# The discretised step dt of a Mamba layer is kept in its PSUM bank, and its product with u moves from GpSimd to VectorE

## The chip, the cores and the metric

The kernel runs on one core of one Trainium2 chip. The metric is the device time of one launch in microseconds (us); the number compared is the median of several runs. A profiled execution is one more run of the same program, with every instruction recorded.

## What is computed

Four graph layers over 4096 nodes with 128 features, each followed by a residual sum and a layer norm. The fourth is the one that matters here: one adjacency product, a ReLU, a norm, and a Mamba block over the 4096 rows, of which this is the core (cut):

```
xz = h @ w_in
xc, z = (xz[:, :D_INNER], xz[:, D_INNER:])
u = jax.nn.silu(xconv)
dbc = u @ w_xp
dt = jax.nn.softplus(dbc[:, :DT_RANK] @ w_dt + b_dt)
dA = jnp.exp(dt[:, :, None] * A[None])
dBu = dt[:, :, None] * B[:, None, :] * u[:, :, None]
hst = dAt * hst + dBut
y = ys + u * D_skip
return (y * jax.nn.silu(z)) @ w_out
```

D_INNER is 256 (two halves of 128 partitions, h = 0 and 1), D_STATE is 16.

## The kernel before

The first 620 us or so are the first three layers and the start of the fourth; the change does not touch them. The rest, `fast_mamba`, works on 8 chunks (c or k, 0 to 7) of 512 rows. Each chunk has 16 turns, one for each state n, so that turn t = 16 c + n, and t runs from 0 to 127. Each engine has its own program in a fixed, hand-written order; semaphores alone tie them together. A turn has two halves, and for each half:

- **ScalarE** writes the decay exp(dt * A_n) into a PSUM bank (`act_main`, L1713). Four banks serve for this, two for each half, taken in turn, so a decay may be written only when the one of two turns earlier is no longer needed. It then copies the last column of the state for the next chunk (`act_keep`, L1695, semaphore `kept`).
- **GpSimd** writes the input term dtu * B_n into SBUF (`pool_main`, L1755), where dtu = dt * u is made once for a chunk.
- **VectorE** runs the scan over the 512 rows (`dve_scan`, L1802), with decay and input term.
- The product with C_n is VectorE's in eight turns of a chunk (`dve_product`, L1809) and GpSimd's in the other eight, n = 1, 3, 4, 6, 8, 10, 11 and 13 (L1763). GpSimd makes it two turns later, and waits for `kept` of that turn before it.
- **TensorE** adds the products up over n by an identity matmul (L1601). At a new chunk the first sum waits for VectorE's gate of the last chunk (`dve_gate`, L1816 and L1819), which in turn needs the last sum. In chunks 0 to 4 TensorE also does the adjacency product of chunk c + 3 (L697), in pieces between the sums.

Beside this, spread over the turns by three tables of steps, chunk c + 1 is prepared: its norm, its projections, u, and then dt. The last steps of dt are these. At n = 11 ScalarE takes relu, |x| and exp(-|x|). At n = 12 it writes a rounded helper into the decay bank of the next turn, and VectorE corrects it (step "a", L1783). At n = 13 ScalarE takes the logarithm into the decay bank of turn 14 (L1684), which needs another activation table than the exp of the decays, so the table is loaded and loaded back (ACT_TABLE_LOAD). VectorE then does step "bc": for each half it adds relu to that bank in place (L1789) and subtracts the rest into SBUF, which is dt (L1791). The decay of turn 14 goes into the same banks, so ScalarE waits in `act_main` for both halves of dt. GpSimd makes dtu at n = 15 (`pool_dtu`, L1739). The B and C rows come over SyncE's DMA queue, each broadcast to 128 partitions; the store that feeds them (`bc_out`) is issued at n = 11.

Of the kernel before, what the change touches and what calls it, by code (L numbers as in the profile page):

```python
# [62 lines left out]
def build(nc, x, adj, W0, b0, Hv, W2, B2, gcn_w, gcn_b, ln_g, ln_b, w_in, conv_w, conv_b, w_xp,  # L63
          w_dt, b_dt, A_log, D_skip, w_out, out):
    with ExitStack() as ctx:
# [1048 lines left out]
        def transposed(G, count, what):  # L1114
# [3 lines left out]
            with nc.Block() as block:  # L1118
# [28 lines left out]
                def _(pe):  # L1147
# [25 lines left out]
        names = ("ax_ps ax_sb h_ps h_rdy hvar hrstd hn hT_ps hT_sb xz_ps xz_sb conv_rdy carried u_rdy dbc_ps "  # L1173
                 "dtr_rdy bc_rdy dt_ps sp_abs sp_exp sp_ln dt_rdy dtu_rdy b_ps b_rdy c_ps cs_rdy dA_rdy dBu_rdy scanned kept "
                 "prod_v prod_p summed yz_rdy o_ps o_read ovar orstd o_rdy o_out osb_free A_rdy "
                 "cw_in wk_rdy stage_rdy bc_out sp_p sp_a zs_rdy hpow opow lnc_rdy").split()
        m = {n: sem("m_" + n) for n in names}
        b_in = [sem(f"m_b_in{i}") for i in range(BUFS)]
        c_in = [sem(f"m_c_in{i}") for i in range(BUFS)]
# [284 lines left out]
        def fast_mamba(m):  # L1464
# [15 lines left out]
            def own(k):  # L1480
                v = region(k + 1 if k + 1 < NC else 2)
                return dict(u=v[0:2], dt=v[2:4], zs=v[4:6], dtu=v[6:8], nr=[v[6], nr1], stage=v[7])
# [133 lines left out]
            def act_prep(act, k, step):  # L1616
# [62 lines left out]
                else:  # L1679
                    for h in range(NH):  # L1680
                        act.wait_ge(m["sp_a"], NH * k + h + 1)
                        if k:
                            free(act, (k - 1) * S + SP_LN + 1, h)
                        nc.scalar.activation(sp_bank(k, SP_LN, h)[:, :], ev[h], ACT.Ln, bias=1.0)\  # L1684
                            .then_inc(m["sp_ln"], 1)

            def act_keep(act, t, h):

                if is_pool(t):
                    w = w_pairs[pair(t)][h]  # L1690
                    act.wait_ge(m["scanned"], NH * t + h + 1)
                else:
                    w = decay(t, h)
                    act.wait_ge(m["prod_v"], done_v(t) - NH + h + 1)
                nc.scalar.copy(state[:, h, t % S:t % S + 1], w[:, CH - 1:CH]).then_inc(m["kept"], 1)  # L1695
# [5 lines left out]
            def act_main(act, t):  # L1701
                c, n = t // S, t % S
                if n == 0:
                    act.wait_ge(m["dt_rdy"], NH * c + NH)
                k = c + 1
                if n == SP_P + 1 and k < NC:
                    act.wait_ge(m["sp_a"], NH * k + NH)
                if n == SP_LN + 1 and k < NC:
                    act.wait_ge(m["dt_rdy"], NH * k + NH)
                for h in range(NH):  # L1710
                    if t >= 2:
                        free(act, t, h)
                    nc.scalar.activation(decay(t, h)[:, :], own(c)["dt"][h], ACT.Exp, scale=Aneg[:, h, n:n + 1])\  # L1713
                        .then_inc(m["dA_rdy"], 1)
# [8 lines left out]
            def pool_norm(pool, k, mv4, nb, i, ready, powered, done):  # L1723
# [5 lines left out]
                nc.gpsimd.tensor_tensor(mst[:, i + 1, :], mst[:, i, :], neg_half[:, 0:4], ALU.pow).then_inc(powered, 1)  # L1729
                pool.wait_ge(powered, 3 * k + 3)  # L1730
                nc.gpsimd.tensor_tensor(nb[:, :], nb[:, :], mst[:, i + 1, :], ALU.mult).then_inc(done, 1)

            def pool_dtu(pool, k):
                o = own(k)
                for h in range(NH):
                    pool.wait_ge(m["dt_rdy"], NH * k + h + 1)
                    if h == 1:
                        pool.wait_ge(m["bc_out"], 16 * (k + 1))
                    nc.gpsimd.tensor_tensor(o["dtu"][h], o["dt"][h], o["u"][h], ALU.mult).then_inc(m["dtu_rdy"], 1)  # L1739

            def pool_main(pool, t):
                c, n = t // S, t % S
# [32 lines left out]
            def dve_prep(dve, seq, k, step):  # L1775
                o = own(k)
                if step == "stats":
                    dve.wait_ge(m["h_rdy"], k + 1)
                    bn_of(seq, hbuf, 0, mvs, m["hvar"])
                elif step == "a":  # L1780
                    for h in range(NH):
                        dve.wait_ge(m["sp_p"], NH * k + h + 1)
                        nc.vector.scalar_tensor_tensor(out=o["nr"][h], in0=sp_bank(k, SP_P, h)[:, :], scalar=1.0, in1=ev[h],  # L1783
                                                       op0=ALU.subtract, op1=ALU.subtract).then_inc(m["sp_a"], 1)
                else:
                    for h in range(NH):
                        dve.wait_ge(m["sp_ln"], NH * k + h + 1)
                        b = sp_bank(k, SP_LN, h)[:, :]
                        seq(nc.vector.tensor_tensor(b, b, o["dt"][h], ALU.add))  # L1789
                        dve.wait_ge(m["sp_a"], NH * k + h + 1)  # L1790
                        nc.vector.tensor_tensor(o["dt"][h], b, o["nr"][h], ALU.subtract)\  # L1791
                            .then_inc(m["dt_rdy"], 1)

            def dve_scan(dve, t):
                n = t % S
# [35 lines left out]
            with nc.Block() as block:  # L1831
# [78 lines left out]
                def _(act):  # L1910
# [6 lines left out]
                    act_prep(act, 1, "ax")  # L1917
                    for step in ("z0", "z1", "x0", "silu", "stage", "dt0", "dt1", "exp", "p", "ln"):
                        act_prep(act, 0, step)
                    act_prep(act, 2, "ax")  # L1920
                    for k, step in [s for t in range(-4, 0) for s in steps(ACT_STEPS, t)]:
                        act_prep(act, k, step)
# [16 lines left out]
                def _(pool):  # L1939
# [1 line left out]
                    nc.gpsimd.memset(lnc[:, 1, :], -1.0).then_inc(m["lnc_rdy"], 1)  # L1941
                    pool.wait_ge(m["lnc_rdy"], 2)
                    pool_norm(pool, 0, mvs, hnb, 0, m["hvar"], m["hpow"], m["hrstd"])
                    pool_dtu(pool, 0)
                    for t in range(TN):
                        c, n = t // S, t % S
                        pool_main(pool, t)
                        if n == 0 and c + 1 < NC:
                            pool_norm(pool, c + 1, mvs, hnb, 0, m["hvar"], m["hpow"], m["hrstd"])
                        if n == 15 and c + 1 < NC:  # L1950
                            pool_dtu(pool, c + 1)
                        if n == 14 and c:
                            pool_norm(pool, c - 1, omv4, onb, 2, m["ovar"], m["opow"], m["orstd"])
                    pool_norm(pool, NC - 1, omv4, onb, 2, m["ovar"], m["opow"], m["orstd"])
# [88 lines left out]
```

## Time and profile before

| | us |
|---|---|
| median of 3 runs | 1211.57 |
| lowest and highest | 1211.02, 1212.73 |
| the profiled execution | 1209.5 |
| its span, first to last instruction | 1207.6 |

| engine | busy us | share of the span |
|---|---|---|
| TensorE (PE) | 1029.9 | 85% |
| VectorE (DVE) | 820.6 | 68% |
| ScalarE (ACT) | 590.5 | 49% |
| GpSimd (POOL) | 555.4 | 46% |

GpSimd's share misleads: all its large work lies in the last 580 us, where it is busy for 513 us. The part to read is therefore from 620 us on, chunk by chunk, and the places where one chunk passes to the next.

### The profile page before, as it was taken

The page shows a single profiled execution, that of the slowest core. Times are in us where ns is not written, and L with a number is a line of the kernel's source. Part 1 is how long each engine was busy: PE and PEld are TensorE (multiplying, and loading weights), DVE is VectorE, ACT ScalarE, POOL GpSimd, SP SyncE. Part 2 cuts the span into 40 slices and gives each one's busy share as a digit, 9 for nine tenths or more (in the row PEclk, how much of TensorE's full clock was granted, in tenths as well). Part 3 has the DMA queues.
Part 4 walks back from the last instruction along what each step waited for, and adds up shares of the span by engine and source line. Part 5 has one row for each costly group of instructions (what it writes and reads, how often), then busy time and mean ns, then how long its engine had stood idle before and what let it go on. Part 6 is the DMA issues. An engine that isn't in the chain of part 4 may idle for free.

```text
span 1207.6 us, 14505 instructions
## 1 busy us (share of the span) xinstructions
PE 1029.9 (85%) x4822; PEld 519.0 (43%) x4822; DVE 820.6 (68%) x1389; ACT 590.5 (49%) x1204; POOL 555.4 (46%) x550
## 2 busy tenths in 40 slices
PE   4777789999966999999979989898998988787673
PEld 3444455554433555554434334343443433333231
DVE  5788989960635644442036896987969779998983
ACT  3667778840323110111255755555655567667541
POOL 0000000000210000000027899897988979999992
PEclk9886789999987999999999999899998999888787
DMA  8778889920000000000022334332433434344330
GB/s 281 224 231 280 295 288 313 314 91 1 1 0 9 1 1 1 1 1 18 1 63 92 137 114 137 117 122 90 139 121 109 137 100 141 124 135 153 132 130 29
DMA packets 64383, 141.18 MB, mean 117 GB/s; under 512 B 8744, under 2 KB 13616, under 8 KB 64304
## 3 DMA queue, kind: packets, MB, share of 16 engines
q1 hardware_dynamic: 64304, 140.22, 35.0%
q8 instruction: 39, 0.64, 0.2%
q14 instruction: 40, 0.33, 0.1%
HBM read 137.57 MB, written 2.62 MB: 116 GB/s over the span
## 4 chain that ended last, share of the span: by engine, by line
PE 23%; issue 10%; DVE 9%; POOL 8%; ACT 2%; POOLq 0%; DVEq 0%; ACTq 0%
PE bank L1601 10%; PE bank L697 7%; POOL z L1755 4%; PE bank L1571 3%; DVE bank L1802 2%; POOL z L1763 1%; DVE bn L1768 1%; POOL big L1755 1%; DVE z L1809 1%; DVE z L1802 1%; POOL big L1763 1%; PE bank L1586 1%; ACT bank L1713 1%; PE bank L1565 1%; PE bank L1577 1%
## 5 line engine op out<-in xcount | busy, mean ns | idle before, releaser
L1755 POOL TENSOR_TENSOR z<-big 128x512 f32<-128x512 f32 x184 | 229.2, 1273 | 14.7 <-PE bank L1601 14.2
L1601 PE MATMUL bank<-z,ident 128*128 128x512 f32 x368 | 193.6, 660 | 49.2 <-DVE z L1809 42.6
L729 PE MATMUL bank<-z,big 128*128 128x388 bf16 x1024 | 171.1, 329 | 18.3 <-DVE z L798 18.3
L1713 ACT ACTIVATE bank<-big,alog 128x512 f32<-128x512 f32 x256 | 166.3, 684 | 38.8 <-DVE big L1791 24.1
L697 PE MATMUL bank<-big,z 128*128 128x512 fp8e4 x768 | 183.1, 385 | 1.4 <-PEq L705 1.0
L437 PE MATMUL bank<-big,z 128*128 128x512 fp8e4 x672 | 162.6, 388 | 0.1
L514 ACT ACTIVATE z<-z 128x1024 f32<-128x1024 uint32 x128 | 134.7, 1054 | 40.8 <-DVE q_mem L554 40.6
L1802 DVE TENSOR_TENSOR_SCAN bank<-bank,state,z 128x512 f32<-128x512 f32 x94 | 116.5, 1280 | 37.2 <-ACT bank L1713 14.8
L729 PEld LDWEIGHTS bank<-z,big 128*128 128x128 fp8e4 x1024 | 99.6, 97 | 89.6 <-DVE z L798 18.5
L1601 PEld LDWEIGHTS bank<-z,ident 128*128 128x128 f32 x368 | 74.3, 208 | 141.1 <-DVE z L1809 65.8
L625 DVE CAST big<-bank 128x1024 fp8e4<-128x1024 bf16 x96 | 117.2, 1221 | 24.8 <-PE bank L461 23.6
L1802 DVE TENSOR_TENSOR_SCAN z<-bank,state,z 128x512 f32<-128x512 f32 x90 | 110.4, 1268 | 28.3 <-ACT bank L1713 21.5
L697 PEld LDWEIGHTS bank<-big,z 128*128 128x128 bf16 x768 | 74.9, 99 | 115.6 <-issue 44.6
L461 PE MATMUL bank<-ident_bf,q_mem 128*128 128x128 bf16 x1024 | 90.2, 240 | 39.9 <-DVE q_mem L554 39.3
L1763 POOL TENSOR_TENSOR z<-z,big 128x512 f32<-128x512 f32 x90 | 112.5, 1273 | 12.6 <-ACT state L1695 12.6
L362 POOL TENSOR_TENSOR dinv<-deg,neg_half 128x4 f32<-128x4 f32 x8 | 10.8, 1344 | 208.1 <-DVE deg L590 208.1
L461 PEld LDWEIGHTS bank<-ident_bf,q_mem 128*128 128x128 bf16 x1024 | 73.4, 109 | 73.8 <-DVE q_mem L554 56.9
L1601 PE MATMUL bank<-big,ident 128*128 128x512 f32 x144 | 76.7, 660 | 21.2 <-DVE big L1809 18.0
L437 PEld LDWEIGHTS bank<-big,z 128*128 128x128 bf16 x672 | 64.1, 100 | 64.8 <-issue 4.5
L1755 POOL TENSOR_TENSOR big<-big 128x512 f32<-128x512 f32 x72 | 89.9, 1274 | 1.1 <-PE bank L1601 1.0
L720 POOL TENSOR_TENSOR st_b<-miss,neg_half 128x4 f32<-128x4 f32 x8 | 8.1, 1015 | 170.8 <-DVE miss L839 170.8
L554 DVE TENSOR_SCALAR q_mem<-z 128x1024 bf16<-128x1024 f32 x128 | 85.5, 685 | 1.2 <-DMA z<-in_adj_dram 0.9
(205 smaller groups left out, 1263.2 us busy)
## 6 DMA issues: line engine op xcount, KB each, us to landing
z<-in_adj_dram SPq DMA_DIRECT2D x128, 512.0 KB, 4.8
big<-bc_rows SPq DMA_DIRECT2D x256, 256.0 KB, 3.5
out_dram<-q_mem SPq DMA_DIRECT2D x8, 256.0 KB, 2.5
z<-in_L_gnn_conv_w_dram SPq DMA_DIRECT2D x1, 512.0 KB, 3.6
bc_rows<-big SPq DMA_DIRECT2D x8, 64.0 KB, 2.7
win<-in_L_gnn_w_in_dram SPq DMA_DIRECT2D x1, 256.0 KB, 2.6
wout<-in_L_gnn_w_out_dram SPq DMA_DIRECT2D x1, 128.0 KB
big<-in_L_gnn_W_dram SPq DMA_DIRECT2D x1, 64.0 KB, 1.8
```

What stands on the lines that cost most here:

```text
L437: last = nc.tensor.matmul(acc(k)[:, :], z, at8[:, 4 * k:4 * k + 4, jb, :], start=(jb == 0 and part == 0), stop=(jb == T - 1 and part == 2))
L461: last = nc.tensor.transpose(bank[p % 2][:, :].bitcast(BF16)[:, b * P:(b + 1) * P], q01[:, p % 2, b * P:(b + 1) * P], ident_bf[:, :])
L514: nc.scalar.activation(a, a.bitcast(U32), ACT.Copy, scale=2.0 ** -23, accum_out=miss[:, p:p + 1]).then_inc(bits_sum, 1)
L554: nc.vector.tensor_scalar(q01[:, p % 2, :], a, 1.0, None, ALU.is_equal).then_inc(q_rdy, 1)
L625: nc.vector.tensor_copy(big[:, p * PW:(p + 1) * PW], bank[p % 2][:, :].bitcast(BF16), saturate=False)\
L697: last = nc.tensor.matmul(l3_bank(k)[:, :], z1[:, jb, part * D:(part + 1) * D], at8[:, 4 * k:4 * k + 4, jb, :], start=(i == 0), stop=(i == ...
L729: last = nc.tensor.matmul(bank[r % 8][:, 0:ZW], at8[:, r, jb, :], z2[:, jb, 0:ZW], start=(jb == 0), stop=(jb == T - 1))
L1601: nc.tensor.matmul(Y[h][:, :], ident[:, :], w_pairs[pair(t)][h], start=first_of_chunk(t), stop=last_of_chunk(t)).then_inc(m["summed"], 1)
L1713: nc.scalar.activation(decay(t, h)[:, :], own(c)["dt"][h], ACT.Exp, scale=Aneg[:, h, n:n + 1])\
L1755: nc.gpsimd.tensor_tensor(w_pairs[pair(t)][h], own(c)["dtu"][h], bs[t % BUFS], ALU.mult)\
L1763: nc.gpsimd.tensor_tensor(w, w, cs_[s % BUFS], ALU.mult).then_inc(m["prod_p"], 1)
L1802: nc.vector.tensor_tensor_scan(w if is_pool(t) else dA, dA, w, state[:, h, n:n + 1], ALU.mult, ALU.add)\
```

## The change

VectorE's subtraction now leaves dt in the PSUM bank, in place. VectorE then multiplies the bank by u into dtu, both halves, in the same step (n = 13), and ScalarE copies the bank to SBUF after that, half by half (`act_dt`), ahead of the decay of turn 14. The copy of a half waits for the product of that half, so that the two engines do not read one bank at once. `pool_dtu` is gone, in all chunks and before the first one. The wait for `bc_out`, needed since half 1 of dtu takes the space of the stored rows, goes with the product to VectorE.

```
+            def act_dt(act, k):
+
+                for h in range(NH):
+                    act.wait_ge(m["dtu_rdy"], NH * k + h + 1)
+                    nc.scalar.copy(own(k)["dt"][h], sp_bank(k, SP_LN, h)[:, :]).then_inc(m["dt_rdy"], 1)
...
                 if n == SP_LN + 1 and k < NC:
+                    act_dt(act, k)
                     act.wait_ge(m["dt_rdy"], NH * k + NH)
...
-            def pool_dtu(pool, k):
-                o = own(k)
-                for h in range(NH):
-                    pool.wait_ge(m["dt_rdy"], NH * k + h + 1)
-                    if h == 1:
-                        pool.wait_ge(m["bc_out"], 16 * (k + 1))
-                    nc.gpsimd.tensor_tensor(o["dtu"][h], o["dt"][h], o["u"][h], ALU.mult).then_inc(m["dtu_rdy"], 1)
...
-                        nc.vector.tensor_tensor(o["dt"][h], b, o["nr"][h], ALU.subtract)\
-                            .then_inc(m["dt_rdy"], 1)
+                        nc.vector.tensor_tensor(b, b, o["nr"][h], ALU.subtract).then_inc(m["sp_b"], 1)
+                    for h in range(NH):
+                        dve.wait_ge(m["sp_b"], NH * k + h + 1)
+                        if h == 1:
+                            dve.wait_ge(m["bc_out"], 16 * (k + 1))
+                        nc.vector.tensor_tensor(o["dtu"][h], sp_bank(k, SP_LN, h)[:, :], o["u"][h], ALU.mult)\
+                            .then_inc(m["dtu_rdy"], 1)
...
                     for step in ("z0", "z1", "x0", "silu", "stage", "dt0", "dt1", "exp", "p", "ln"):
                         act_prep(act, 0, step)
+                    act_dt(act, 0)
                     act_prep(act, 2, "ax")
...
                         if n == 0 and c + 1 < NC:
                             pool_norm(pool, c + 1, mvs, hnb, 0, m["hvar"], m["hpow"], m["hrstd"])
-                        if n == 15 and c + 1 < NC:
-                            pool_dtu(pool, c + 1)
```

The order on VectorE from the scan of turn 13 to the scan of turn 14, at the end of chunk 3. Names are the memories: "bank" is PSUM, "big" and "z" are SBUF. Before:

```order
878 L1802 SCALAR_TENSOR_TENSOR z<-bank,state,z 128x512 x2
879 L1789 TENSOR_TENSOR bank<-bank,big 128x512
880 L1791 TENSOR_TENSOR big<-bank,big 128x512
881 L1789 TENSOR_TENSOR bank<-bank,big 128x512
882 L1791 TENSOR_TENSOR big<-bank,z 128x512
883 L1802 SCALAR_TENSOR_TENSOR bank<-bank,state,big 128x512 x2
```

After:

```order
882 L1806 SCALAR_TENSOR_TENSOR z<-bank,state,z 128x512 x2
883 L1788 TENSOR_TENSOR bank<-bank,big 128x512
884 L1790 TENSOR_TENSOR bank<-bank,big 128x512
885 L1788 TENSOR_TENSOR bank<-bank,big 128x512
886 L1790 TENSOR_TENSOR bank<-bank,z 128x512
887 L1795 TENSOR_TENSOR big<-bank,big 128x512 x2
888 L1806 SCALAR_TENSOR_TENSOR bank<-bank,state,big 128x512 x2
```

The subtraction (L1790 now) writes the bank and no longer SBUF, and the two products L1795 stand between it and the scan.

The order on ScalarE at the end of chunk 1, from the logarithm (L1684) to the relu of a later chunk's h (L1627). Before:

```order
283 L1684 ACTIVATE bank<-z 128x512
284 L1684 ACTIVATE bank<-q_mem 128x512
285 L1713 ACT_TABLE_LOAD
286 L1713 ACTIVATE bank<-big,alog 128x512 x2
287 L1695 COPY state<-z 128x1 x2
288 L1627 ACTIVATE z<-bank 128x512
```

After:

```order
285 L1684 ACTIVATE bank<-z 128x512
286 L1684 ACTIVATE bank<-q_mem 128x512
287 L1691 COPY big<-bank 128x512 x2
288 L1720 ACT_TABLE_LOAD
289 L1720 ACTIVATE bank<-big,alog 128x512 x2
290 L1701 COPY state<-z 128x1 x2
291 L1627 ACTIVATE z<-bank 128x512
```

The two copies (L1691) stand ahead of the load of the exp's table, which stood right behind the logarithm.

GpSimd loses one row at each change of chunk; this is the one from chunk 1 to 2. Before, with its products of turns 15 and 13 ahead and those of the next chunk's turn 0 behind:

```order
140 L1755 TENSOR_TENSOR z<-big 128x512 x2
141 L1763 TENSOR_TENSOR z<-z,big 128x512 x2
142 L1739 TENSOR_TENSOR big<-big 128x512 x2
143 L1755 TENSOR_TENSOR big<-big 128x512 x2
```

After:

```order
138 L1754 TENSOR_TENSOR z<-big 128x512 x2
139 L1762 TENSOR_TENSOR z<-z,big 128x512 x2
140 L1754 TENSOR_TENSOR big<-big 128x512 x2
```

The row L1739 is gone and nothing else has moved there.

## Rows read from the trace of the kernel before

**Rows 1.** Windows: stretch, length, busy us (instructions) by engine, granted clock, DMA.
```profile
core 0: us, PE busy (x) PEld busy (x) DVE busy (x) ACT busy (x) POOL busy (x), PEclk, DMA share, GB/s
920.00:994.00 74.00, 68.64 (x220) 30.61 (x219) 58.76 (x76) 44.12 (x99) 64.73 (x59) 0.96 0.37 119
1058.60:1123.50 64.90, 51.71 (x114) 21.12 (x112) 59.18 (x71) 45.13 (x101) 64.47 (x59) 0.87 0.40 134
```

**Rows 2.** Timeline of VectorE, chunk 2 to 3: start, us, operation, idle before and its releaser.
```profile
838.41 0.69 DVE L1791 TENSOR_TENSOR big<-bank,big 128x512 f32<-128x512 f32 x1
839.02 0.69 DVE L1789 TENSOR_TENSOR bank<-bank,big 128x512 f32<-128x512 f32 x1
839.74 0.69 DVE L1791 TENSOR_TENSOR big<-bank,z 128x512 f32<-128x512 f32 x1
841.19 2.47 DVE L1802 TENSOR_TENSOR_SCAN bank<-bank,state,z 128x512 f32<-128x512 f32 x2 [0.76 <-ACT bank L1713]
```

**Rows 3.** Timeline of ScalarE in chunk 2 and at its end.
```profile
804.40 1.15 ACT L1657 ACTIVATE big<-big 128x512 f32<-128x512 f32 x2
805.57 1.28 ACT L1713 ACT_TABLE_LOAD   x1
806.86 1.30 ACT L1713 ACTIVATE bank<-big,alog 128x512 f32<-128x512 f32 x2
...
835.35 1.28 ACT L1713 ACT_TABLE_LOAD   x1
840.47 1.30 ACT L1713 ACTIVATE bank<-big,alog 128x512 f32<-128x512 f32 x2 [3.83 <-DVE big L1791]
...
846.97 0.59 ACT L1622 COPY big<-bank 128x512 f32<-128x512 f32 x1
```

**Rows 4.** Timeline of TensorE at three changes of chunk, 0 to 1, 1 to 2, 2 to 3.
```profile
697.96 1.99 PE L1601 MATMUL bank<-z,ident 128*128 128x512 f32 x4 [2.54 <-DVE z L1809]
...
710.05 1.98 PE L1601 MATMUL bank<-z,ident 128*128 128x512 f32 x4
...
772.30 3.78 PE L1601 MATMUL bank<-z,ident 128*128 128x512 f32 x4 [4.99 <-DVE z L1809]
...
784.08 1.13 PE L1601 MATMUL bank<-big,ident 128*128 128x512 f32 x2 [0.37 <-DVE big L1819]
...
846.33 3.57 PE L1601 MATMUL bank<-z,ident 128*128 128x512 f32 x4 [5.00 <-DVE z L1809]
...
856.84 1.98 PE L1601 MATMUL bank<-z,ident 128*128 128x512 f32 x4 [0.37 <-DVE big L1819]
```

**Rows 5.** Timeline at the start of chunk 0, ScalarE's relu of h and TensorE's transpose.
```profile
626.10 0.60 ACT L1627 ACTIVATE z<-bank 128x512 f32<-128x512 f32 x1 [1.85 <-DVE big L1791]
...
633.33 1.11 PE L1557 MATMUL bank<-ident,z 128*128 128x128 f32 x4 [7.55 <-ACT z L1631]
```

**Rows 6.** Timeline of GpSimd at the changes of chunk 2 to 3, 4 to 5, 5 to 6, 6 to 7.
```profile
844.47 2.48 POOL L1739 TENSOR_TENSOR big<-big 128x512 f32<-128x512 f32 x2
...
1005.33 2.48 POOL L1763 TENSOR_TENSOR big<-big 128x512 f32<-128x512 f32 x2
...
1053.61 2.49 POOL L1763 TENSOR_TENSOR big<-big 128x512 f32<-128x512 f32 x2
...
1070.17 2.49 POOL L1763 TENSOR_TENSOR z<-z,big 128x512 f32<-128x512 f32 x2
...
1133.30 2.48 POOL L1763 TENSOR_TENSOR z<-z,big 128x512 f32<-128x512 f32 x2
```

**Rows 7.** Timeline of ScalarE, the state copies that the last four rows of rows 6 wait for.
```profile
1004.75 0.19 ACT L1695 COPY state<-big 128x1 f32<-128x1 f32 x1 [1.88 <-DVE big L1802]
...
1052.57 0.27 ACT L1695 COPY state<-big 128x1 f32<-128x1 f32 x2
...
1069.83 0.19 ACT L1695 COPY state<-z 128x1 f32<-128x1 f32 x1 [0.83 <-DVE z L1802]
...
1132.54 0.19 ACT L1695 COPY state<-z 128x1 f32<-128x1 f32 x1 [2.60 <-DVE z L1802]
```

**Rows 8.** Timeline of VectorE, the scan of turn 112 (first of chunk 7).
```profile
1124.85 2.51 DVE L1802 TENSOR_TENSOR_SCAN bank<-bank,state,z 128x512 f32<-128x512 f32 x2 [0.75 <-issue]
```

More of the change, by code:

```diff
@@ L1175, in build @@
                  "prod_v prod_p summed yz_rdy o_ps o_read ovar orstd o_rdy o_out osb_free A_rdy "
-                 "cw_in wk_rdy stage_rdy bc_out sp_p sp_a zs_rdy hpow opow lnc_rdy").split()
+                 "cw_in wk_rdy stage_rdy bc_out sp_p sp_a sp_b zs_rdy hpow opow lnc_rdy").split()
         m = {n: sem("m_" + n) for n in names}
@@ L1943, in _ @@
                     pool_norm(pool, 0, mvs, hnb, 0, m["hvar"], m["hpow"], m["hrstd"])
-                    pool_dtu(pool, 0)
                     for t in range(TN):
```

## Prediction

> **What bounds the kernel now.** I read the windows of single chunks first. In chunks 5 to 7 GpSimd is full: 64.47 of 64.90 us [rows 1]. In chunks 1 to 4 a chunk takes 74 us and no engine is full: GpSimd has 64.73 and TensorE 68.64. The timeline shows why. Such a chunk is one ring of two pieces. From the gate on TensorE works without a pause to the last projection of dt; then a chain between ScalarE and VectorE makes dt, and TensorE stands still for 5.00 us until the product of turn 14 comes [rows 4]. That product stands behind the scan of turn 14, which waits for its decay, which waits for both halves of dt [rows 2, 3]. So GpSimd sets the pace of the last three chunks only, and the making of dt lies on the path of the first five. The change shortens GpSimd's list and lengthens that chain.
>
> **What GpSimd loses.** Eight pairs of 2.48 us [rows 6], 2.5 with the handover. It can come back only where GpSimd's list is the path, that is in chunks 5 to 7, and there only as far as GpSimd does not then wait for something else.
>
> **What the chain gains.** I follow the change from chunk 2 to 3. The last subtraction starts at 839.74, as before; that it now writes PSUM costs nothing, since L1789, which does so, takes 0.69 like L1791 [rows 2]. The two products of u follow at VectorE's pitch, 839.02 - 838.41 = 0.61 us, and last 0.69 as the other operations with one input in PSUM: the second starts at 840.96 and ends at 841.65. The copy of half 1 waits for it. A copy from PSUM takes 0.59 [rows 3], so it ends at 842.26; the copy of half 0 runs beside the second product and costs nothing. Then comes what the diff does not show. Before, the load of the exp's table stood at 835.35, right behind the logarithm, inside ScalarE's wait of 3.83 us, and was hidden. Now the copies stand ahead of it in ScalarE's list, and the load behind them, with no wait left to hide it. Where a load follows work directly, it starts as that ends (805.55 to 805.57) and the next exp starts 1.29 later, at 806.86 [rows 3]. So the decay starts at 842.28 + 1.29 = 843.57 and the scan 0.72 behind it, as before, at 844.29 in place of 841.19. **The chain grows by 3.10 us**: 1.2 for the products, 0.6 for a copy, 1.3 for the load.
>
> The Trainium skill gives another price for the load: "ScalarE: Activation LUTs", section "What ACT_TABLE_LOAD costs", has about 1283 ns and then a drain of about 1380 ns for every switch. The trace agrees with the first and shows no second: the exp starts at once. By the page the chain would grow by 4.5.
>
> **Where the 3.10 falls.**
>
> Chunk 0. The products take VectorE 1.2 and the copies another 0.6; then the copy of ax, some 0.5, and only then the relu of chunk 1's h, which was at 626.10. That is 2.2 later. It is the start of a chain through GpSimd's norm to TensorE, which stands for 7.55 us before it [rows 5]. On GpSimd that norm queues behind the products that waited for dtu, and those come earlier. So the cost lies between 0 and 2.2; I take **1.2**.
>
> Chunk 0 to 1. Here TensorE stands only 2.54 us and comes back at 1.99 us for four matmul rows; after 5 us it comes back at 3.78 and 3.57 [rows 4], which is the lower of the two clocks (1.2 against 2.4 GHz). With 3.10 more it stands 5.64 and will be slow too. From its return to the first sum of the next chunk it takes 784.08 - 772.30 = 11.78 us in one chunk and 10.51 in another. From 701.06 that gives 711.6 to 712.8 against 710.05: +1.5 to +2.8, I take **2.2**. The rest of the 3.10 is what the pair taken off GpSimd gives back.
>
> Chunks 1 to 2, 2 to 3, 3 to 4. TensorE waits for the chain before, and the gate lets it go after; nothing in the ring has slack, as the wait of 0.37 us for the gate shows [rows 4]. All of it counts: **3 x 3.10 = 9.3**.
>
> Chunks 4 to 7. Now GpSimd's list is the path, and I ask how soon it would wait. It takes the product of turn n = 1 of a new chunk only when ScalarE has kept that turn's state. In chunk 5 the state is there at 1004.94 and GpSimd comes at 1005.33: slack 0.39. In chunk 6 it is 1070.02 and 1070.17: slack 0.15. In chunk 7, 1132.73 and 1133.30: 0.57 [rows 6, 7]. So VectorE's scans are already nearly as late as GpSimd, and what is taken off GpSimd between them only makes it wait there. Chunk 5 becomes 3.10 - 0.39 = 2.71 later. VectorE idles behind GpSimd within a chunk and so starts the next chain with that lag: 2.71 + 3.10 = 5.81. At turn 93 GpSimd has 0.77 of slack (1052.84 to 1053.61), is 5.04 late, gets 2.5 back, and then meets the late state of turn 97: 5.81 - 0.15 = 5.66. Last chunk: 5.66 + 3.10 = 8.76, less the 0.75 that VectorE idled before the scan of turn 112 [rows 8], less 0.57: **7.4**. From there GpSimd has no pause to the end and keeps it.
>
> Costed at nothing: the wait for the store `bc_out` comes some 5 us earlier than before, but that store is issued two turns before; SyncE's loads wait for GpSimd and VectorE as before. If it were late, VectorE would stand and everything with it.
>
> Sum: 1.2 + 2.2 + 9.3 + 7.4 = 20.1 us. The span of 1207.6 becomes 1227.7, the profiled execution 1209.5 becomes 1229.6, and the median 1211.57, which lies 2.1 above that execution, becomes **1231.7**.
>
> **The rivals.**
>
> 1. The load of the table does not come to lie on the path, because ScalarE's fetch runs ahead of the copies. For it: the load has no semaphore of its own. Against it: its start sits at the end of the work ahead [rows 3]. The chain then grows by 1.81. Chunk 0 keeps its 1.2; the first change gives +0.2 to +1.5, so 0.9; the next three 3 x 1.81 = 5.4; the last three 3 x 1.81 less the same slacks (0.39 + 0.15 + 0.75 + 0.57 = 1.86), so 3.6. Together 11.1: 1222.7.
>
> 2. GpSimd is the bound and gets relief, the other side. With the chain unchanged, GpSimd wins until it meets the kept states: 0.39, then 0.54, then 0.54 + 0.75 + 0.57 = 1.9 us, and at most a pair of 2.5 at the change from chunk 0 to 1: 1207.2. This decides only while the chain grows by less than those slacks, 0.15 to 0.77 us a chunk; two products alone are 1.2. The same mechanism taken by sums alone, as if each instruction lay on the path (16 x 1.24 less 16 x 0.61 = 10 us), gives 1201.5. The Trainium skill speaks for that one: "GPSIMD Engine Reference", section "Performance versus the Vector engine", holds that elementwise work belongs on VectorE, about twice as fast. The trace agrees on the speed, not on the place.
>
> 3. A switch of table has a tail: the exp behind the load starts later than the load's own row says, by as much again, 1.28 us [rows 3]. Seven changes at 1.28 are 9.0 more: 1240.7. Against it: the load ends at 806.85 and the exp starts at 806.86. The page named above speaks for this one, with its drain.
>
> 4. A longer pause of TensorE keeps its lower clock longer. Of four changes two already take 11.78 and so pay fully; the other two could go from 10.51 to 11.78: 2.5 more, 1234, inside the forecast's own range.
>
> That the change does not do what it says can be left out: the order shows the products, the copies and the load where I cost them.
>
> **How the numbers follow.** Forecast and rival 4 (1227 to 1237): 0.70. Rival 1 (1220 to 1226): 0.12. Rival 3 (1238 to 1244): 0.06. Rival 2: 0.07. An unforeseen balance within 0.2% (2.4 us, about what a measurement of this kernel can tell from no change): 0.05. So slower 0.88, same 0.05, faster 0.07. The range takes in the forecast, nearly all of rival 1 and a part of rival 3: 1221 to 1240.
>
> **What would show it.** In the profile of the changed kernel, VectorE's idle time before the scan of turn 14 grows from 0.76 to about 2.65 us; ScalarE shows copy, load, exp without gaps; TensorE's pause at the end of chunks 1 to 4 grows from 5.0 to about 8.1; GpSimd waits for kept states in chunks 5 to 7, where it had no pause; a chunk of the 74 us kind takes 77. I am wrong if the load runs beside the copies or ahead of them, if TensorE's pause stays near 5 (then something else hides the chain), or if GpSimd has no pauses in the last chunks.

## The result, and the profile after

| | before, us | after, us |
|---|---|---|
| median of 4 runs each | 1211.62 | 1228.14 |
| lowest and highest | 1211.02, 1212.73 | 1226.83, 1228.71 |
| the profiled execution, its span | 1209.5, 1207.6 | 1228.7, 1226.1 |

The ratio is 1.0134, 95% interval 1.0097 to 1.0171: the change makes the kernel 16.5 us slower. Forecast was 20.1 us slower, 1231.7, in a range of 1221 to 1240.

Busy times of the page after (engine, busy us, share of the span, instructions):

```profile
PE 1033.3 (84%) x4822; PEld 520.3 (42%) x4822; DVE 829.7 (68%) x1405; ACT 600.2 (49%) x1220; POOL 535.3 (44%) x534
```

GpSimd lost the 20 us of its sixteen products, VectorE and ScalarE gained 9 and 10. By sums that is a gain for the engine that is fullest late in the kernel. The end is set elsewhere, at the change from chunk to chunk. VectorE at the change from chunk 2 to 3, which answers to [rows 2]:

```profile
846.91 0.70 DVE L1790 TENSOR_TENSOR bank<-bank,z 128x512 f32<-128x512 f32 x1
847.52 1.28 DVE L1795 TENSOR_TENSOR big<-bank,big 128x512 f32<-128x512 f32 x2
851.46 2.47 DVE L1806 TENSOR_TENSOR_SCAN bank<-bank,state,z 128x512 f32<-128x512 f32 x2 [2.66 <-ACT bank L1720]
```

ScalarE in the same place, as [rows 3]:

```profile
848.24 1.18 ACT L1691 COPY big<-bank 128x512 f32<-128x512 f32 x2 [5.72 <-DVE big L1795]
849.44 1.28 ACT L1720 ACT_TABLE_LOAD   x1
850.74 1.30 ACT L1720 ACTIVATE bank<-big,alog 128x512 f32<-128x512 f32 x2
```

Two products, then a copy, then the load of the table, then the decay, one behind the other without a gap. From the start of the last subtraction to the scan it takes 851.46 - 846.91 = 4.55 us, before 841.19 - 839.74 = 1.45: 3.10 more, and VectorE's idle time ahead of the scan is 2.66 where it was 0.76.

TensorE at the changes of chunk 0 to 1, 1 to 2, 2 to 3 and 3 to 4, as [rows 4], the return after the pause and then the first sum of the new chunk for each, and its return at the change 4 to 5:

```profile
704.01 3.78 PE L1601 MATMUL bank<-z,ident 128*128 128x512 f32 x4 [5.64 <-DVE z L1813]
...
715.36 1.98 PE L1601 MATMUL bank<-z,ident 128*128 128x512 f32 x4 [0.38 <-DVE big L1823]
...
780.70 3.72 PE L1601 MATMUL bank<-z,ident 128*128 128x512 f32 x4 [8.09 <-DVE z L1813]
...
791.26 1.98 PE L1601 MATMUL bank<-big,ident 128*128 128x512 f32 x4 [0.38 <-DVE big L1823]
...
856.60 3.78 PE L1601 MATMUL bank<-z,ident 128*128 128x512 f32 x4 [8.09 <-DVE z L1813]
...
868.44 1.98 PE L1601 MATMUL bank<-z,ident 128*128 128x512 f32 x4 [0.37 <-DVE big L1823]
...
933.78 3.78 PE L1601 MATMUL bank<-big,ident 128*128 128x512 f32 x4 [8.09 <-DVE big L1813]
...
944.59 1.98 PE L1601 MATMUL bank<-z,ident 128*128 128x512 f32 x4 [0.37 <-DVE big L1823]
...
1009.93 7.25 PE L1601 MATMUL bank<-z,ident 128*128 128x512 f32 x12 [8.09 <-DVE z L1813]
```

The pause is 8.09 for 5.00, and 5.64 for 2.54 at the first change: 3.10 more each time.

GpSimd in chunks 5 to 7, as [rows 6], waits now for the kept state at each of the places where it had no pause:

```profile
1021.91 1.27 POOL L1762 TENSOR_TENSOR big<-big 128x512 f32<-128x512 f32 x1 [2.09 <-ACT state L1701]
...
1073.07 1.27 POOL L1762 TENSOR_TENSOR big<-big 128x512 f32<-128x512 f32 x1 [2.34 <-ACT state L1701]
...
1089.35 2.49 POOL L1762 TENSOR_TENSOR z<-z,big 128x512 f32<-128x512 f32 x2 [2.31 <-ACT state L1701]
...
1154.25 2.49 POOL L1762 TENSOR_TENSOR z<-z,big 128x512 f32<-128x512 f32 x2 [1.95 <-ACT state L1701]
```

The windows show the same of whole stretches: most of chunk 4, of the first kind (75.9 to 77.2 us from return to return, for 72.8 to 74.0), and a stretch in chunk 6 (columns as in [rows 1]).

```profile
943.00:1018.50 75.50, 66.06 (x212) 29.42 (x210) 59.55 (x78) 46.06 (x102) 62.18 (x57) 0.95 0.35 115
1083.00:1141.00 58.00, 44.36 (x105) 18.98 (x103) 51.33 (x62) 39.33 (x85) 53.19 (x47) 0.90 0.37 128
```

GpSimd, which was busy for 64.47 of 64.90 us late in the kernel, is now busy for 53.19 of 58.00. Only in the last chunk is it still nearly full (from 1141 to 1202 us it is busy for 58.89 of 61.00).

**How runs differ in the part before.** The first three layers, which no edit here touches, end at different times from run to run. The mark is VectorE's first step "bc" of chunk 0. Before and after:

```profile
623.25 0.70 DVE L1789 TENSOR_TENSOR bank<-bank,big 128x512 f32<-128x512 f32 x1 [1.14 <-ACT bank L1684]
```

```profile
625.78 0.70 DVE L1788 TENSOR_TENSOR bank<-bank,big 128x512 f32<-128x512 f32 x1 [1.14 <-ACT bank L1684]
```

So 2.53 of the 18.5 us between the two spans come from there. From the mark to the end it is 584.35 us before and 600.32 after, 16.0 more, close to the 16.5 of the medians. I give this "from the mark" for every experiment, since it leaves that spread out. It is one execution of each kernel. e5 and e10 below are one and the same kernel, and read 1.5 us apart by it (3.0 at GpSimd's last product), so a difference of 1 or 2 us says little.

### The profile page after: what moved, and what is told of

Same layout as the page of the kernel before. It is cut to its first block, busy times and chain, and to the rows that moved or that the text cites. A ratio compares the mean times of both kernels' runs of the same rounds, so it can differ in the third digit from the quotient of the medians.

```text
span 1226.1 us, 14521 instructions
## 1 busy us (share of the span) xinstructions
PE 1033.3 (84%) x4822; PEld 520.3 (42%) x4822; DVE 829.7 (68%) x1405; ACT 600.2 (49%) x1220; POOL 535.3 (44%) x534
## 4 chain that ended last, share of the span: by engine, by line
PE 25%; DVE 10%; POOL 8%; issue 6%; ACT 4%; DVEq 0%; POOLq 0%; ACTq 0%
PE bank L697 9%; PE bank L1601 9%; PE bank L1571 4%; POOL z L1754 4%; POOL z L1762 2%; DVE bank L1806 2%; POOL big L1754 1%; DVE z L1806 1%; DVE z L1813 1%; PE bank L1565 1%; DVE bn L1767 1%; PE bank L1586 1%; POOL big L1762 1%; DVE bank L1788 1%; DVE bank L1820 1%
## 5 line engine op out<-in xcount | busy, mean ns | idle before, releaser
L625 DVE CAST big<-bank 128x1024 fp8e4<-128x1024 bf16 x96 | 117.1, 1221 | 27.2 <-PE bank L461 26.0
```

The source lines that it names most:

```text
L625: nc.vector.tensor_copy(big[:, p * PW:(p + 1) * PW], bank[p % 2][:, :].bitcast(BF16), saturate=False)\
```

## Experiments

The theory: the way from dt to the scan of turn 14 is the path at every change of chunk; the products, the copy and the load lengthen it by 1.2, 0.6 and 1.3 us, and what GpSimd is spared is worth next to nothing. The rivals: the load is not on the path; dt in PSUM is dear in itself; GpSimd's pauses, or TensorE's clock, make the loss.

Four kernels first; their runs of the kernel before had a median of 1212.23.

**e1_load_early.** The changed kernel, with a one-column exp behind the logarithm (not in chunk 0), so that the load stands ahead of the copies again:

```
                         nc.scalar.activation(sp_bank(k, SP_LN, h)[:, :], ev[h], ACT.Ln, bias=1.0)\
                             .then_inc(m["sp_ln"], 1)
+                    if k:
+                        nc.scalar.activation(warm[:, :], half[:, :], ACT.Exp)
```

> The changed kernel, with one exp of a single column put right behind the logarithm in chunks 1 to 7. It forces the load of the exp's table to the place that it had before the change; the copies need no table of their own. My theory says that the load is 1.3 us of the 3.10 that each change of chunk got longer. It then goes into ScalarE's wait: VectorE's idle time before the scan of turn 14 falls from 2.66 to about 1.35 us, TensorE's pause from 8.09 to 6.8. Seven changes at up to 1.29, less where GpSimd's list takes over: 7 to 9 us below the changed kernel's 1228.1, about 1220. The rival, that the load runs beside the copies or counts for nothing: no difference, 1228.

Measured: 1218.48, ratio 1.0049 (1.003 to 1.0068), 6.3 above its runs of before where the changed kernel is 16.5 above; from the mark +5.7. ScalarE at the change 2 to 3:

```profile
838.15 1.28 ACT L1688 ACT_TABLE_LOAD   x1
839.45 0.20 ACT L1688 ACTIVATE warm<-half 128x1 f32<-128x1 f32 x1
843.85 1.18 ACT L1694 COPY big<-bank 128x512 f32<-128x512 f32 x2 [4.21 <-DVE big L1798]
845.07 1.30 ACT L1723 ACTIVATE bank<-big,alog 128x512 f32<-128x512 f32 x2
```

The load lies in the wait again, and the copies run with exp's table in place. VectorE's idle time is 1.38, TensorE's pause 6.81, both 1.28 less than after. So the load, which the diff does not name, is about 10 of the 16.5 us. Seven loads off the path, all counted, would be 9.0; the rest is no more than two executions of one kernel differ by.

**e2_copies_only.** The changed kernel, with the products on GpSimd from the copied dt, as before the change; the copies, and the load behind them, stay.

```
             def act_dt(act, k):
                 for h in range(NH):
-                    act.wait_ge(m["dtu_rdy"], NH * k + h + 1)
+                    act.wait_ge(m["sp_b"], NH * k + h + 1)
```

> The changed kernel, but the product dt * u is back on GpSimd, from the copy in SBUF, at turn 15. So dt passes through its PSUM bank and ScalarE copies it, and nothing else is changed against the kernel before. By my theory the chain has one copy (0.6) and the load (1.3) and no products, 1.9 us a change of chunk against the kernel before: VectorE's idle time before the scan of turn 14 about 2.65 us. Chunk 0 about +1, the first change about +1, three at 1.9, the last three together about 3.7, since GpSimd has its full list: 11.4 in all, about 1223. The rival, that the products on VectorE are what costs: about 1212, as before.

Measured: 1220.53, ratio 1.0094 (1.0062 to 1.0125); from the mark +6.8. ScalarE:

```profile
841.55 0.58 ACT L1691 COPY big<-bank 128x512 f32<-128x512 f32 x1 [0.75 <-DVE bank L1798]
842.15 1.28 ACT L1720 ACT_TABLE_LOAD   x1
843.45 1.30 ACT L1720 ACTIVATE bank<-big,alog 128x512 f32<-128x512 f32 x2
```

The pause is 6.90, 1.9 more than before: one copy and one load. So 8.3 of the 16.5 us are there with no product moved (6.8 of 16.0 from the mark; 11.4 were expected, and six runs that spread over 14 us can't tell these apart).

**e3_products_only.** The kernel before, with the products on VectorE behind the subtractions, from dt in SBUF; no copies.

```
+                    for h in range(NH):
+                        dve.wait_ge(m["dt_rdy"], NH * k + h + 1)
+                        if h == 1:
+                            dve.wait_ge(m["bc_out"], 16 * (k + 1))
+                        nc.vector.tensor_tensor(o["dtu"][h], o["dt"][h], o["u"][h], ALU.mult)\
+                            .then_inc(m["dtu_rdy"], 1)
```

> The kernel before, with the products on VectorE, from dt in SBUF, after both halves of dt are signalled; no copies, and the load where it was. By my theory the two products (1.2 us) run while ScalarE makes the decay of turn 14, for which VectorE idled 0.76 us before, so a change of chunk gets longer by 0.4 us only, and GpSimd has lost its pair: +1.2 in chunks 1 to 4, something back in chunk 0 and at the first change (1.5), and in the last three chunks at most the slacks: 1209 to 1212. The rival, that work moved to VectorE costs its own length: 7 x 1.2, about 1220. The other rival, that GpSimd sets the pace: 7 x 2.5 less, 1195 to 1205.

Measured: 1213.66, ratio 1.0020 (1.0001 to 1.0038); from the mark +2.2. VectorE does not wait ahead of the scan of turn 14 any more; of the 1.2 us of the products, 0.76 fall into the wait that was there, and TensorE's pause is 5.35. GpSimd is busy for 537.5 us (535.3 in the changed kernel, 555.4 before), and nothing comes of it: it waits 28.9 us for kept states where it waited 19.8. The groups by line, from 620 us on, of this kernel and of the kernel before:

```profile
L1755 POOL TENSOR_TENSOR z<-z,big 128x512 f32<-128x512 f32 x90 | 112.7, 1274 | 20.5 <-ACT state L1695 20.5
...
L1755 POOL TENSOR_TENSOR big<-big 128x512 f32<-128x512 f32 x38 | 47.8, 1281 | 8.6 <-ACT state L1695 8.4
```

```profile
L1763 POOL TENSOR_TENSOR z<-z,big 128x512 f32<-128x512 f32 x90 | 112.5, 1273 | 12.6 <-ACT state L1695 12.6
...
L1763 POOL TENSOR_TENSOR big<-big 128x512 f32<-128x512 f32 x38 | 47.5, 1274 | 7.2 <-ACT state L1695 7.2
```

The expected 1209 to 1212 was missed by 1.7 us. By the profiled execution the first five chunks are not the reason: at TensorE's return at the change 4 to 5 this kernel is 0.7 us behind the kernel before, counted from the mark, and at GpSimd's product of turn 127 it is 3.6 behind. So 2.9 us came in the last three chunks, where a gain was expected. Why is open; in e6, which has the products on VectorE as well, the last three chunks lose nothing (188.1 us from that return to that product, 188.4 in the kernel before, 188.3 to 188.6 in e5, e8, e9 and e10, and 191.3 here).

e2 and e3 don't add up to the change: 8.3 and 1.4 against 16.5. Alone, the products lie beside the decay of turn 14 and use the idle 0.76, which is 5.3 us if all seven changes count in full; in the changed kernel the decay comes behind them, and no idle time takes them in. The 1.5 us that are left are within the spread.

**e4_pool_pair_back.** The changed kernel, in which GpSimd makes the pair of products once more in each chunk, at its old place. This is repeated work, and only the turns of GpSimd wait for it.

```
+                        if n == 15 and c + 1 < NC:
+                            pool_dtu(pool, c + 1)
```

> The changed kernel, and GpSimd makes the same product once more into the same place at turn 15 and before chunk 0, and its own products wait for that. It puts 2.5 us back into GpSimd's list of each chunk. By my theory GpSimd waits for kept states after each change of chunk, 2.0 to 2.3 us in chunks 5 to 7, so the pair goes into that wait: +1.7 in chunk 0, where GpSimd's first products come later, and 0.2 to 0.5 in each of the last three: 2 to 3.5 us more, about 1231. The rival, that what was taken off GpSimd paid its length in the last three chunks and at the first change: +7.5 to +10, about 1237.

Measured: 1230.87, ratio 1.0155 (1.012 to 1.019), beside 1.0134 (1.0097 to 1.0171) of the changed kernel; from the mark +19.8, beside 16.0. So the 20 us taken off GpSimd were worth 2 to 4 by these readings, and the intervals overlap. The trace shows where: TensorE's sums that wait for VectorE's product of turn 12 in chunk 0 start 66.06 us behind the mark and 63.52 in the changed kernel, so the pair put back ahead of chunk 0 costs 2.5. In the last three chunks it costs next to nothing: 192.9 us from TensorE's return at the change 4 to 5 to GpSimd's product of turn 127, and 192.5 in the changed kernel.

Four more; their runs of the kernel before had a median of 1210.7.

**e5_half_waits.** The kernel before. The decay of turn 14 waits half by half:

```
-                if n == SP_LN + 1 and k < NC:
-                    act.wait_ge(m["dt_rdy"], NH * k + NH)
                 for h in range(NH):
+                    if n == SP_LN + 1 and k < NC:
+                        act.wait_ge(m["dt_rdy"], NH * k + h + 1)
```

> Base: the kernel before. Only ScalarE's wait ahead of the decay of turn 14 is changed: it waits for dt half by half instead of for both halves. Theory (the chain from dt to the scan of turn 14 is the path at the changes of chunk 0 to 4): VectorE's idle 0.76 us ahead of that scan goes to zero, TensorE's pause falls from 5.0 to about 4.2, and 0.76 x 4 = 3.0 us are won, 1 more or less by TensorE's clock: about 1208 to 1210 beside 1211.6 for the kernel before. Rival (the chain costs by the step, and only because something else in the changed kernel is slow, a bank or a port): nothing is won, 1211 to 1213.

Measured: 1207.75, ratio 0.9992 (0.997 to 1.0015), which leaves it open: ten of the twelve runs lie between 1202.5 and 1210.7, two at 1216.3 and 1219.6. From the mark -4.4. The idle 0.76 is gone and the pause is 4.14:

```profile
848.69 3.54 PE L1601 MATMUL bank<-z,ident 128*128 128x512 f32 x4 [4.14 <-DVE z L1809]
```

It was run again, as **e10_half_waits_again**, beside runs of before with a median of 1211.6:

> The version of the kernel before with the decay of turn 14 waiting for dt half by half, once more, since its first interval held both a gain and none. Theory: the pauses of 4.14 us for 5.00 are worth 3 us, 1207 to 1209 beside about 1211. Rival: the lower median of the first time was the spread of the part before the fourth layer, which the edit does not touch: 1210 to 1212.

Measured: 1206.75, ratio 0.9964 (0.9934 to 0.9995); from the mark -5.8. So a chain that is 0.76 to 0.86 us shorter makes the kernel faster, by 3 to 5 us in the two medians. The chain counts in both directions.

**e6_mended.** The changed kernel with the same work in another order: each product right behind its own subtraction, each half copied and its decay made in turn, the load early.

```
             for h in range(NH):
+                if n == SP_LN + 1 and k < NC:
+                    act_dt(act, k, (h,))
+                    act.wait_ge(m["dt_rdy"], NH * k + h + 1)
...
                         nc.vector.tensor_tensor(b, b, o["nr"][h], ALU.subtract).then_inc(m["sp_b"], 1)
-                    for h in range(NH):
                         dve.wait_ge(m["sp_b"], NH * k + h + 1)
```

> Base: the changed kernel, with the same work, in another order. VectorE multiplies each half by u right behind its subtraction; ScalarE takes each half in turn (copy, then decay) and loads exp's table early, behind the logarithm, by a one-column exp. Theory: the load and the copies lie beside VectorE's work, the scan of turn 14 waits only for the second product, so the chain is 1.2 - 0.76 = 0.45 us longer than before. Four changes of chunk 1.8, chunk 0 about 1.2, and in the last three chunks the pair taken off GpSimd is worth 0 to 2: about 1213 to 1215. Rival (dt in PSUM costs in itself: its reads from both engines and the copies): near the version with the early load alone, 1217 to 1219.

Measured: 1214.95, ratio 1.0036 (1.0024 to 1.0048), +4.3; from the mark +3.9. VectorE at the change 2 to 3:

```profile
841.12 0.70 DVE L1793 TENSOR_TENSOR bank<-bank,z 128x512 f32<-128x512 f32 x1
841.86 0.69 DVE L1797 TENSOR_TENSOR big<-bank,big 128x512 f32<-128x512 f32 x1
842.47 1.28 DVE L1808 TENSOR_TENSOR_SCAN bank<-bank,state,z 128x512 f32<-128x512 f32 x1
843.92 1.29 DVE L1808 TENSOR_TENSOR_SCAN bank<-bank,state,z 128x512 f32<-128x512 f32 x1 [0.18 <-ACT bank L1723]
```

The pause is 5.90, 0.9 more than before and not the 0.45 expected: a product right behind the subtraction that it needs starts 0.74 after it where the pitch of independent ones is 0.61, and 0.18 is waited ahead of the second half of the scan. So 12 of the 16.5 us come back with another order and a one-column exp, dt still in PSUM and still read from there by both engines. The rival "dear in itself" is out.

**e7_load_late.** The kernel before with one thing added, a one-column copy that waits for dt, so that the load comes behind it:

```
                 if n == SP_LN + 1 and k < NC:
                     act.wait_ge(m["dt_rdy"], NH * k + NH)
+                    nc.scalar.copy(warm[:, :], half[:, :])
```

> Base: the kernel before, with one thing added: a one-column copy on ScalarE behind the wait for dt, ahead of the decay of turn 14, so that the load of exp's table stands behind the wait and not inside it. No copy of dt, no product on VectorE. Theory: copy and load put about 1.5 us on the chain, VectorE's idle ahead of the scan of turn 14 goes from 0.76 to about 2.2. Four changes at 1.5 and the last three at 1.5 less their slacks (about 2.7 in all): 6 + 1.8 = 7.8, about 1218 to 1221. Rival A (the load runs ahead of the copy and costs nothing): 1212. Rival B (a switch has a tail of another 1.3 to 1.4 us): 1227 or more, and idle of 3.5.

Measured: 1218.88, ratio 1.0059 (1.0046 to 1.0072), +8.2; from the mark +6.9. ScalarE and VectorE at the change 2 to 3 (this run reached the mark at 635.98, so its times stand 12.7 us later):

```profile
855.03 0.19 ACT L1711 COPY warm<-half 128x1 f32<-128x1 f32 x1 [5.12 <-DVE big L1793]
855.23 1.28 ACT L1715 ACT_TABLE_LOAD   x1
856.52 1.30 ACT L1715 ACTIVATE bank<-big,alog 128x512 f32<-128x512 f32 x2
```

```profile
857.25 2.47 DVE L1804 TENSOR_TENSOR_SCAN bank<-bank,state,z 128x512 f32<-128x512 f32 x2 [2.25 <-ACT bank L1715]
```

One column copied costs 8 us, by where it puts the load: the pause is 6.48, 1.48 more than before, of which 0.19 is the copy itself. There is no tail behind the load: it ends at 856.51, and the exp starts at 856.52.

**e8_first_five_only.** The changed kernel for chunks 0 to 4; for chunks 5 to 7 dt and dtu are made as before.

```
                 if n == SP_LN + 1 and k < NC:
-                    act_dt(act, k)
+                    if k < 5:
+                        act_dt(act, k)
...
+                        if n == 15 and 5 <= c + 1 < NC:
+                            pool_dtu(pool, c + 1)
```

> Base: the changed kernel, but the steps of dt for chunks 5, 6 and 7 are made as in the kernel before (dt to SBUF, products on GpSimd, no copies). Theory: chunks 0 to 4 cost what they cost in the changed kernel, 1.20 + 1.58 + 8.42 = 11.2 by the trace, less up to 2.1 for the change from chunk 4 to 5 if that is the one left out of the 8.42 or counted with the last three; the last three add nothing: 1220 to 1223. Rival (the loss lies with GpSimd's pauses in chunks 5 to 7, and the first five are mostly TensorE's clock): under 1218. Rival (the last three are limited by GpSimd's list, so the change costs nothing there): 1226 to 1229, like the changed kernel.

Measured: 1220.75, ratio 1.0088 (1.0075 to 1.0102), +10.1; from the mark +9.3. The changed kernel is 16.0 above before from the mark, which would put the last three chunks at 6.7 and the first five at 9.3. But the end of the kernel differs from execution to execution (see the tail, below). Counted from the mark to GpSimd's product of turn 127, which leaves the end out, this kernel is 11.2 above before and the changed kernel 18.4: 7.2 for the last three chunks and 11.2 for the first five.

**e9_stats_later.** e5, and for the outputs of chunks 0 to 2 VectorE's statistics of the output norm, which stood ahead of the scan of turn 13, come in turn 2 of the next chunk, with the norm, the scaling and the store behind them.

```
                nc.vector.tensor_tensor(osb, PB[:, :], xs2[:, c * CH:(c + 1) * CH], ALU.add).then_inc(m["o_read"], 1)
-                dve.wait_ge(m["o_read"], c + 1)
-                bn_of(seq, osb, 4, omv4, m["ovar"])
+                if not late(c):
+                    dve_out_stats(dve, seq, c)
...
+                        if n == 2 and late(c - 2):
+                            dve_out_stats(dve, seq, c - 2)
```

> Base: the kernel before with the decay of turn 14 waiting half by half. Added: for the outputs of chunks 0 to 2, VectorE's statistics of the output norm (four rows of 0.30 and 0.18, 2.1 us) no longer stand ahead of the scan of turn 13 but in turn 2 of the next chunk; the norm on GpSimd, the scaling on ScalarE and the store follow them. Nothing is added to or taken from the work. Theory (whatever VectorE does between the scans of turns 12 and 14 lies on the path, not dt alone): the three changes of chunk 1 to 2, 2 to 3 and 3 to 4 get 2.1 us shorter each, 6.3 in all, 1 to 2 more or less by TensorE's clock: about 1201 to 1203. Rival (ScalarE's logarithm sets the start of the steps of dt as well, its slack is 0.3 us): under 1 us a change, 1206 to 1208. Rival (the moved work stands in front of something in turn 2): no gain, 1208 or more.

Measured: 1201.24, ratio 0.9904 (0.9872 to 0.9936), beside 1211.6; from the mark -11.2. TensorE's return at the changes 1 to 2, 2 to 3, 3 to 4 and 4 to 5:

```profile
774.95 1.98 PE L1601 MATMUL bank<-z,ident 128*128 128x512 f32 x4 [1.94 <-DVE z L1809]
...
844.66 2.57 PE L1601 MATMUL bank<-z,ident 128*128 128x512 f32 x4 [1.94 <-DVE z L1809]
...
914.40 1.98 PE L1601 MATMUL bank<-big,ident 128*128 128x512 f32 x4 [1.94 <-DVE big L1809]
...
986.32 7.25 PE L1601 MATMUL bank<-z,ident 128*128 128x512 f32 x12 [4.14 <-DVE z L1809]
```

The pause falls by 2.2 where the statistics were moved, and stays where they were not. From return to return it is 69.7 us where e5 has 71.9. What lies on the path is not dt alone but all that VectorE does from the scan of turn 12 to that of turn 14. The median is 5.5 us below that of e10, measured beside the same runs, where three times 2.1 was expected. This version beats both kernels.

## Why the prediction was right

**The chain's 3.10.** Right in each part: products 1.28 for two, copies 1.18 for two with one beside a product, load 1.28, no gap. VectorE's idle time was forecast at 2.65 and is 2.66; the pause at 8.1 and is 8.09. e7 confirms the load by itself, and e1 and e2 split the rest. The load was the largest part, and it came from the order, not from the diff.

**Chunk 0, 1.2.** TensorE's transpose came at 633.33 [rows 5] and comes at 637.06; less the 2.53 of the part before that is 1.20. The 1.2 was picked between 0 and 2.2 and not worked out, so that it hit is luck. What was worked out holds: ScalarE's relu of h comes 2.10 later (2.2 forecast), and GpSimd's norm behind it 1.20.

```profile
637.06 0.78 PE L1557 MATMUL bank<-ident,z 128*128 128x128 f32 x4 [3.42 <-ACT z L1631]
```

**Chunk 0 to 1, 2.2.** Mis-sized: the first sum of chunk 1 moved from 710.05 to 715.36, in all 5.31 - 2.53 - 1.20 = 1.58. The pause (5.64) and the slow return (3.78) are as forecast, and from return to first sum it took 11.35 us, where I had taken 10.51 to 11.78 as the bounds. But the return came 0.78 sooner than the 1.20 and the 3.10 make it (704.01 - 697.96 - 2.53 = 3.52): the sums behind the product of turn 12 in chunk 0, at 686.35 before and 689.30 after, are only 0.42 late, so most of chunk 0's 1.20 was won back within chunk 0. There GpSimd's pair does count, as e4 shows, and the forecast had booked what it gives back one change later. The 1.58 lies in the range given, 1.5 to 2.8.

**Three changes at 3.10, 9.3.** They are 1.87, 4.42 and 2.13, together **8.42**. The pause grew by 3.10 at each; what is uneven is TensorE's way from its return to the first sum, 10.56, 11.84 and 10.81 us after, 11.78, 10.51 and 11.76 before. "Nothing in the ring has slack" was right, but the ring's own work isn't a constant. The difference is how long TensorE stays at the lower level of its clock: over these ways the granted clock was 0.83, 0.74 and 0.81 after, and 0.74, 0.84 and 0.75 before.

**The last three chunks, 7.4.** **7.17**, by GpSimd's product of turn 127, at 1181.53 before and 1202.43 after: 20.90 - 2.53 - 1.20 - 1.58 - 8.42 = 7.17. Two errors cancelled. VectorE had 0.90 us idle ahead of its gate of chunk 5, in the place of which it now has none; I had not listed it, and it gave 0.9 back. In chunk 5 about 0.7 was lost more, since TensorE stayed longer at the lower clock there: two rows of the next projection (L1565) took 1.91 us where they had taken 1.02, and GpSimd waits 0.49 for a state behind them. VectorE's idle time before:

```profile
1065.74 0.76 DVE L1816 SCALAR_TENSOR_TENSOR bank<-big,dsk,bank 128x512 f32<-128x512 f32 x1 [0.90 <-PE bank L1601]
```

After:

```profile
1084.94 0.75 DVE L1820 SCALAR_TENSOR_TENSOR bank<-big,dsk,bank 128x512 f32<-128x512 f32 x1
```

The slots of slack worked as told (GpSimd waits 2.09, 2.34, 2.31 and 1.95 for states), and e8 puts the last three chunks at 7.2.

**The tail, 0.** The sum to the end of GpSimd's list is 18.4 us. From there the kernel before took 1207.6 - 1181.53 = 26.07 us and this one 1226.1 - 1202.43 = 23.67. "Keeps it to the end" was wrong by **2.4 us**. Most of it is in the last eight sums, 1.7 us: over them the granted clock was 0.68 before and 1.00 after:

```profile
1183.60 5.40 PE L1601 MATMUL bank<-z,ident 128*128 128x512 f32 x8 [2.15 <-DVE z L1809]
```

```profile
1204.50 3.70 PE L1601 MATMUL bank<-z,ident 128*128 128x512 f32 x8 [0.58 <-DVE z L1813]
```

It isn't the change's doing in any way that the runs show: e4, which has the same chain, takes 5.36 us for them, and e2 takes 3.70. The whole tail is 24.44 in e5 and 25.93 in e10, the same kernel. So of the forecast's miss these 2.4 us are an accident of the two profiled executions, in which the kernel before has the longest tail of all twelve. So 20.1 forecast, less 0.6, less 0.9, less 0.2, less 2.4, is 16.0.

**The rivals.** Rival 1 (the load beside the copies) is out: its row stands behind them, and taking it away gives 10 us. Rival 2 (GpSimd as the bound) is out by e3 and e4: 20 us off its list are worth some 4 at most, and those in chunk 0, not in the last three chunks, where GpSimd was full. Its condition was that the chain grow by less than the slacks; in e5 it shrinks, and there the kernel gets faster without GpSimd's help. The rule of the Trainium skill that I named with it ("GPSIMD Engine Reference", "Performance versus the Vector engine") is right on the speed here, 1.27 us against 0.68, and does not decide the place. Rival 3 is out: exp starts 0.02 us behind the load in the changed kernel and 0.01 in e7. The Trainium skill's drain ("ScalarE: Activation LUTs", "What ACT_TABLE_LOAD costs") is in no trace here; the load's 1.28 is. Rival 4 (a longer pause keeps the lower clock longer) does not hold as a rule: with pauses of 8.09 for 5.00 one way back took longer and two took less.

## What to carry to other kernels

Find first which short chain between engines the others stand still for, and price an edit there by what it adds to that chain; work taken off a fuller engine counts only up to the slack of whoever feeds it. A table of ScalarE is loaded ahead of the first function that needs it, so an instruction put between two functions can bring a load out of the cover of a wait: look at the order, not at the diff. Where two halves are made one after the other, waiting for each half apart, and doing work that nobody waits for (here a norm's statistics) after the chain, took no further work and won 3 to 5 us, and 10 us both together.

## What the hardware showed that I had not expected

TensorE's clock makes the sum of waits uneven. At the changes of chunk up to 4 to 5, after a pause of 5.0 us or more, the first four rows took 3.37 to 3.78 us, which is the lower level (1.2 GHz) for all or nearly all of them: the granted clock is 0.50 over the rows at 704.01 of the changed kernel and at 772.30 of the kernel before, and 1.00 over the rows at 697.96. After 4.14 they took 2.86 to 3.68. After 2.4 to 2.5 they took 1.99 in the kernel before, the higher level (2.4 GHz), and 3.44 and 3.39 in e3 and e7. After 1.94 they took 1.98 twice and 2.57 once. But pause and way back do not go together simply: e6 has a pause 0.91 us shorter than e1 (5.90 and 6.81), and yet from return to return both take 75.0 us in chunk 4. Without the pause a chunk was 67.7 us at best (e3, e4, e7) and 69.1 at most (the changed kernel, e6, e8); the kernel before has 67.8 and 69.0, the changed kernel 67.8, 69.1 and 68.1. In these two kernels the longer ones are those in which the lower level lasts longer behind the return; what decides how long it lasts was not tried and stays open. The difference is 1.3 us a chunk, so a term of 2 or 3 us for one change of chunk is good to that and no better.
